# Moving the attention's weight loads and their split to the end of the scan, in a fused four-layer kernel

## The chip, the cores and the metric

The program runs on the 8 cores of one Trainium2 chip. Each core takes 2 of the 16 sequences and works alone; no core waits for another. The metric is the device time of the slowest core, in microseconds, and the figure given for a kernel is the median of several runs.

## The reference

Per sequence x is 256 tokens by 256 channels. Four layers follow each other, and each ends in a layer norm of the sum of its input and its output:

```python
# layer A's front: a selective scan with 16 states for each of 256 channels
x_dbl = einsum('bld,ed->ble', x, x_proj_w)            # delta_r (128), B (16), C (16)
delta = softplus(einsum('blr,dr->bld', delta_r, dt_proj_w) + dt_proj_b)
h = exp(delta * A) * h + (delta * x) * B              # over the 256 tokens, A = -exp(A_log)
x = layernorm(x + sum_n h[n] * C[n] + x * D)
# FFN 1: three weights made ternary, 1024 hidden units
x = layernorm(x + (silu(x @ wu.T) * (x @ wg.T)) @ wd.T)
# attention: 16 heads of 16, window of 64, softmax
q, k, v = x @ w_qkv.T
x = layernorm(x + attention(q, k, v) @ w_out.T)
# FFN 2: as FFN 1, with its weights as they are
x = layernorm(x + (silu(x @ w_gate.T) * (x @ w_up.T)) @ w_down.T)
```

## The kernel before

The work of each sequence (0 and 1) is cut into pieces with names such as `1.S.dA.15`: the sequence, the stage, the kind, and numbers. The stages are P (projections to delta, B and C), S (the scan, and the preparation of weights), A (first layer norm and FFN 1), B (attention) and C (FFN 2). The order in which each engine goes through its pieces is written out by hand in the table `ORDER_TEXT`, one list for TensorE (pe), ScalarE (act), VectorE (dve), GpSimd (pool) and the queue of DMA issues on SyncE (sp). Each engine runs its list strictly in order, and a piece begins with waits on semaphores for its inputs, so a piece that waits holds up all behind it on its engine.

The scan. For each of the 16 states ScalarE makes the decay factor `exp(delta * A)` into one of three PSUM banks (`dA`, line 729, two instructions of 128x255), and VectorE runs the recurrence over the tokens (`state`, line 857, one tensor_tensor_scan of 128x512). States go in pairs: `dbu` (line 479) multiplies in the rows of B, on VectorE or GpSimd; `prod` (line 489) multiplies by the rows of C, on GpSimd; `sum` (line 1044) adds a pair up on TensorE. The rows of B and C are loads of 256 KB each (`S.B`, `S.C`, line 635), spread from one row in memory over all 128 partitions, into three slots each. A load into a slot waits on the SyncE queue until the `dbu` or `prod` that used the slot last is done.

The weights of the attention. `0.S.weight.0` (line 597) loads `wqkvT` into `qkv_raw` (768 KB) and waits for nothing. `0.S.qkv` (line 762, ScalarE, 128x1536) copies it to `w_qkv_hi` in the shorter fp32r format, and `0.S.low` (line 511, VectorE) subtracts to get the rest. `0.S.weight.1` loads `w_out` (256 KB), and `0.S.weight.2` to `0.S.weight.4` load the three weights of FFN 2, 1024 KB each.

```python
elif kind == "qkv":
    act.wait_ge(s_load[4], 16)
    act.activation(w_qkv_hi[:], qkv_raw[:], ACT.Copy).then_inc(s_qkv, 1)
```

`w_out` and the three weights of FFN 2 count on one semaphore, `s_load[3]`. The pieces `0.B.k` on TensorE (with `s_qkv` at 2) and the first `high2` of VectorE and ScalarE wait for it to reach 64.

FFN 1 of sequence 0 runs inside the scan of sequence 1. For each of its 8 blocks of 128 hidden units TensorE makes up and gate (`0.A.ffn.0.e`, line 1020); ScalarE makes the tanh (the same name, line 756); VectorE multiplies up in (line 908) and then the gate (`0.A.gate`, line 915). For each pair of blocks ScalarE makes the high part `h_hi` (`0.A.high`, line 441) and GpSimd the low part `h_lo` (`0.A.low.0` to `.2`, line 527); `0.A.low.3` is VectorE's. TensorE then multiplies both by `w_down` (`0.A.down`, line 1106). Behind this in TensorE's list stands `1.S.sum.7`, the last sum of sequence 1, from which its layer norm, and all of its later work, follow. At its list's corresponding place VectorE alternates the blocks with `1.S.state.13`, `.14` and `.15`: the two multiplies of blocks 4 and 5 and their gates stand between states 13 and 14, those of blocks 6 and 7 between 14 and 15.

Of the kernel before, what the change touches and what calls it, by code (L numbers as in the profile page):

```python
# [72 lines left out]
        0.P.bcproj 0.P.xproj 1.P.bcproj 0.P.abs 1.P.xproj 0.P.exp 0.P.ln 1.P.abs 0.S.dA.0 0.S.dA.1 0.S.dA.2  # L73
        0.S.du 1.P.relu 1.P.exp 1.P.ln 0.S.dA.3 0.S.dA.4 0.S.dA.5 0.S.dA.6 0.S.sizes.2 0.S.dA.7 0.S.dA.8
        0.S.dA.9 0.S.dA.10 0.S.dA.11 0.S.dA.12 0.S.dA.13 0.S.dA.14 0.S.dA.15 1.S.dA.0 1.S.du 1.S.dA.1
        0.S.qkv 1.S.dA.2 1.S.dA.3 0.S.sum 1.S.dA.4 1.S.dA.5 1.S.dA.6 1.S.dA.7 1.S.dA.8 1.S.dA.9 1.S.dA.10
        0.A.turn.0 1.S.dA.11 1.S.dA.12 0.A.ffn.0.0 0.A.ffn.0.1 1.S.dA.13 0.A.ffn.0.2 0.A.high.0 1.S.dA.14
        0.A.ffn.0.3 1.S.dA.15 0.A.ffn.0.4 0.A.high.1 0.A.ffn.0.5 0.A.ffn.0.6 0.A.high.2 0.A.ffn.0.7
        0.A.high.3 1.S.sum 0.B.turn.1 1.A.turn.0 1.S.high2.1 0.B.k 1.A.ffn.0.0 1.A.ffn.0.1 1.A.ffn.0.2
        1.A.ffn.0.3 1.A.high.0 1.A.ffn.0.4 1.A.ffn.0.5 1.A.high.1 0.B.q 1.A.high.2 1.A.ffn.0.6 1.A.ffn.0.7  # L80
        0.B.score.0.0 0.B.score.0.1 0.B.score.0.2 0.B.score.1.0 0.B.score.1.1 0.B.score.1.2 0.B.ptrans.0.0
        0.B.ptrans.0.2 0.B.ptrans.1.0 0.B.score.2.0 0.B.rd.0 0.B.ptrans.1.2 1.B.turn.1 0.B.score.2.1
        0.B.score.2.2 0.B.score.3.0 0.B.score.3.1 0.B.score.3.2 1.B.k 0.B.ptrans.2.0 0.B.ptrans.2.2
        0.B.ptrans.3.0 0.B.ptrans.3.2 1.B.q 0.B.rd.1 1.B.score.0.0 1.B.score.0.1 1.B.score.0.2 1.B.score.1.0
        1.B.score.1.1 1.B.ptrans.0.0 1.B.ptrans.0.2 1.B.ptrans.1.0 1.B.score.1.2 1.B.score.2.0 1.B.score.2.1
        1.B.ptrans.1.2 1.B.score.2.2 1.B.rd.0 1.B.score.3.0 1.B.score.3.1 1.B.score.3.2 1.B.ptrans.2.0
        0.C.turn.2 1.B.ptrans.2.2 1.B.ptrans.3.0 1.B.ptrans.3.2 0.C.ffn.1.0 1.B.rd.1 0.C.ffn.1.1 0.C.ffn.1.2
        0.C.ffn.1.3 0.C.high.0 0.C.ffn.1.4 0.C.ffn.1.5 0.C.ffn.1.6 0.C.ffn.1.7 1.C.turn.2 1.C.ffn.1.0
# [42 lines left out]
    """,  # L131
    "sp": """
        0.S.raw.0 0.P.rows 0.S.raw.1 0.S.B.0 0.S.B.1 0.S.C.0 1.P.rows 0.S.raw.2 0.S.C.1 0.S.B.2 0.S.B.3
        0.S.C.2 0.S.B.4 0.S.C.3 0.S.B.5 0.S.C.4 0.S.B.6 0.S.C.5 0.S.B.7 0.S.C.6 0.S.weight.0 0.S.C.7 1.S.B.0
        1.S.B.1 1.S.C.0 1.S.B.2 1.S.C.1 1.S.B.3 0.S.weight.1 1.S.C.2 1.S.C.3 1.S.B.4 1.S.B.5 1.S.C.4 1.S.B.6
        1.S.C.5 1.S.B.7 1.S.C.6 1.S.C.7 0.S.weight.2 0.S.weight.3 0.S.weight.4 0.C.store.1 1.C.store.0
        0.C.store.0 1.C.store.1
    """,
}

# [1087 lines left out]
```

## Time and profile before

| | |
|---|---|
| median of 3 runs | 218.53 us (217.46 to 218.66) |
| profiled execution, device time | 219.0 us |
| its span on the slowest core (core 7) | 217.3 us |
| spans of the eight cores | 214.7, 213.1, 213.3, 214.6, 213.0, 214.6, 214.4, 217.3 us |
| TensorE busy on core 7 | 166.6 us (77%) |
| VectorE | 162.0 us (75%) |
| GpSimd | 120.1 us (55%) |
| ScalarE | 116.4 us (54%) |
| DMA | 17.36 MB, of which 17.16 MB on SyncE's queue |

A span is the time from the first to the last instruction of one core. Shares are averages over stages with different limits: until some 100 us VectorE and GpSimd are almost always at work; from some 110 us to the end TensorE is. The rows further down are of core 7 unless their group says otherwise.

### The profile page before, as it was taken

The numbers are of one execution on the slowest core, as the hardware profiler recorded it, in microseconds if no ns is written. First come the engines' busy times: TensorE is split into PE (matmuls) and PEld (weight loads), VectorE is DVE, ScalarE is ACT, GpSimd is POOL, SyncE is SP. The second block draws the span as 40 slices with busy tenths as digits, with TensorE's granted clock in tenths as the row PEclk, the third lists the DMA queues.
The fourth block names the chain that finished last, engine by engine and source line by source line (L and its number), as shares of the span: only waits on it lengthen the run. The fifth ranks groups of instructions, "written<-read, shape, count | busy, mean of one in ns | idle before, by whom it ended". The sixth has DMA issues, their size and how long they took to land.

```text
span 217.3 us, 3113 instructions; the slowest of 8 cores (213.0 to 217.3 us)
## 1 busy us (share of the span) xinstructions
PE 166.6 (77%) x1014; PEld 126.4 (58%) x1014; DVE 162.0 (75%) x278; ACT 116.4 (54%) x318; POOL 120.1 (55%) x79
## 2 busy tenths in 40 slices
PE   7641104733946979977489999998999999999991
PEld 3220002311312437945289978796787998999991
DVE  0158979999998999997738997846786536794773
ACT  2178862316747356720165779984889651426400
POOL 7104399939899999990299595076610000124341
PEclk9995555895799799999959999999999999999999
DMA  4786981423986775991000000000000000000002
GB/s 100 245 222 133 286 145 38 121 88 68 263 190 153 173 143 91 241 301 71 3 0 2 0 5 0 0 3 0 0 3 2 3 0 2 0 3 0 3 24 72
DMA packets 10528, 17.36 MB, mean 80 GB/s; under 512 B 1360, under 2 KB 5136, under 8 KB 10512
## 3 DMA queue, kind: packets, MB, share of 16 engines
q1 hardware_dynamic: 10512, 17.16, 30.9%
q8 instruction: 8, 0.13, 0.3%
q14 instruction: 8, 0.07, 0.2%
HBM read 16.57 MB, written 0.59 MB: 79 GB/s over the span
## 4 chain that ended last, share of the span: by engine, by line
PE 44%; issue 14%; POOL 12%; DVE 11%; DMA 10%; ACT 4%; SPq 2%; POOLq 0%; DVEq 0%; ACTq 0%
PE ps L1020 22%; DMA bs<-bc_rows 6%; PE ps L1153 5%; PE ps L1106 4%; PE ps L1176 3%; DMA d_one<-Dskip 3%; POOL w_gate L506 2%; PE ps L1140 2%; POOL hs L489 2%; DVE hs L479 2%; PE ps L1142 2%; PE ps L1141 2%; DMA gate<-bc_rows 2%; POOL rstd L679 2%; PE ps L1178 2%
## 5 line engine op out<-in xcount | busy, mean ns | idle before, releaser
L729 ACT ACTIVATE ps<-delta,A_neg 128x255 f32<-128x255 f32 x64 | 27.7, 467 | 25.6 <-DVE hs L857 17.4
L1044 PE MATMUL ps<-hs,ident 128*128 128x512 f32 x48 | 26.4, 680 | 15.7 <-POOL hs L489 15.7
L679 POOL TENSOR_TENSOR rstd<-var_eps,half_neg 128x2 f32<-128x2 f32 (+1 forms) x10 | 6.9, 693 | 42.7 <-DVE var_eps L880 42.7
L857 DVE TENSOR_TENSOR_SCAN hs<-ps,hs 128x512 f32<-128x512 f32 x24 | 28.0, 1204 | 1.1 <-POOL hs L479 1.0
L1044 PEld LDWEIGHTS ps<-hs,ident 128*128 128x128 f32 x48 | 9.4, 212 | 26.9 <-issue 19.6
L790 ACT ACTIVATE P<-ps,nb 128x128 f32<-128x128 f32 (+1 forms) x64 | 24.2, 421 | 1.3 <-DVE nb L960 1.2
L489 POOL TENSOR_TENSOR hs<-hs,cs 128x1024 f32<-128x1024 f32 x8 | 20.8, 2596 | 1.3 <-DMA cs<-bc_rows 0.8
L908 DVE SCALAR_TENSOR_TENSOR th<-th,ps 128x256 f32<-128x256 f32 x32 | 13.0, 416 | 10.9 <-ACT gate L758 10.0
L538 POOL TENSOR_TENSOR Kx<-k_parts,head 128x1024 fp32r<-128x1024 f32 x8 | 15.1, 1892 | 5.3 <-PE ps L1142 3.5
L1044 PE MATMUL ps<-th,ident 128*128 128x512 f32 x16 | 9.6, 733 | 8.8 <-POOL th L489 8.8
L756 ACT ACTIVATE th<-ps 128x256 f32<-128x256 f32 x16 | 6.2, 384 | 17.5 <-PE ps L1020 17.5
L790 ACT ACTIVATION_READ_ACCUMULATOR P<-ps,nb 128x1 f32 x64 | 15.1, 236 | 0.0
L1106 PE MATMUL ps<-w_down,h_lo 128*128 128x256 f32 x48 | 13.7, 308 | 1.6 <-DVE h_lo L527 1.6
L960 DVE TENSOR_REDUCE nb<-ps 128x2 f32<-128x384 f32 (+1 forms) x24 | 13.4, 594 | 1.2 <-PE ps L1142 1.1
L1106 PE MATMUL ps<-w_down,h_hi 128*128 128x256 f32 x48 | 12.4, 281 | 0.0
L1176 PE MATMUL ps<-PT,Vz 128*32 128x256 f32 x64 | 12.3, 385 | 0.0
L567 POOL TENSOR_TENSOR h<-th,gate 128x512 f32<-128x512 f32 x4 | 5.3, 1325 | 12.5 <-DVE th L908 8.3
L1153 PE MATMUL ps<-ident,P 128*128 128x128 f32 x96 | 11.8, 273 | 0.1
L1140 PE MATMUL ps<-Kx,q_lo 128*128 128x384 f32 (+1 forms) x24 | 11.3, 472 | 0.5 <-DVE q_lo L941 0.5
L462 POOL TENSOR_TENSOR delta<-delta,du 128x512 f32<-128x512 f32 x2 | 2.5, 1264 | 16.0 <-ACT du L716 16.0
L1153 PEld LDWEIGHTS ps<-ident,P 128*128 128x128 f32 x96 | 10.8, 141 | 0.5 <-ACT P L790 0.3
L1044 PEld LDWEIGHTS ps<-th,ident 128*128 128x128 f32 x16 | 3.2, 223 | 13.2 <-POOL th L489 10.7
(175 smaller groups left out, 576.2 us busy)
## 6 DMA issues: line engine op xcount, KB each, us to landing
bs<-bc_rows SPq DMA_DIRECT2D x11, 256.0 KB, 5.6
cs<-bc_rows SPq DMA_DIRECT2D x11, 256.0 KB, 6.0
gate<-bc_rows SPq DMA_DIRECT2D x10, 256.0 KB, 5.2
w_raw<-wupT SPq DMA_DIRECT2D x1, 1024.0 KB, 7.6
w_raw<-wgateT SPq DMA_DIRECT2D x1, 1024.0 KB, 6.7
w_raw<-wdownT SPq DMA_DIRECT2D x1, 1024.0 KB, 13.2
w_gate<-wgT SPq DMA_DIRECT2D x1, 1024.0 KB, 9.6
w_up<-wuT SPq DMA_DIRECT2D x1, 1024.0 KB, 11.7
```

Source lines behind the costliest of these rows:

```text
L489: eng.tensor_tensor(hs_slots[g % STATES], hs_slots[g % STATES], cs[g % SLOTS][:].unsqueeze(2).broadcast_to([P, 2, DH, T]), ALU.mult).then_ ...
L538: eng.tensor_tensor(Kx[:, u % 2], k_parts[:, u].bitcast(F32).unsqueeze(1).broadcast_to([P, HU, T]), head[:].unsqueeze(2).broadcast_to([P, ...
L729: last = act.activation(dA[g % len(dA)][:, h, 1:], delta[j][:, h, 1:], ACT.Exp, scale=A_neg[:, h, i:i + 1])
L790: last = act.activation(dst, bank(j, "B", kind, u, b)[:, n * wid:(n + 1) * wid], ACT.Exp, bias=nb[:, u % 2, q, h:h + 1], accum_out=den[:, ...
L857: dve.tensor_tensor_scan(flat, dA[(j * NS + i) % len(dA)].rearrange("p h t -> p (h t)"), flat, 0.0, ALU.mult, ALU.add).then_inc(scn.sem, 1)
L960: dve.tensor_reduce(nb[:, u % 2, q, h0:h0 + n], bank(j, "B", kind, u, b)[:, :n * wid].rearrange("p (n w) -> p n w", n=n), AX.X, ALU.max, n ...
L1020: last = nc.tensor.matmul(dst, l, r, start=n == 0, stop=n == len(pairs) - 1)
L1044: last = nc.tensor.matmul(bankY[:], ident[:], hs_slots[(j * NP + n) % STATES][:, m] .rearrange("p h t -> p (h t)"), start=n == 0 and m == ...
L1106: last = nc.tensor.matmul(pb[:, 0:D], l, r, start=q == 0 and n == 0, stop=q == EK // 2 - 1 and n == len(terms) - 1)
L1140: nc.tensor.matmul(dst, q_lo[:, u, q0:q0 + P], k_, start=True, stop=False)
L1153: last = nc.tensor.transpose(pb[:, n * P:(n + 1) * P], x, ident[:])
L1176: nc.tensor.matmul(pb[rows, 0:T], Vz[:, 0, g * HG + h], PT0[:, u, m], start=n == 0, stop=False)
```

## The change

Only the order lists of ScalarE and SyncE change; no instruction is added, removed or altered.

- SyncE: `0.S.weight.0` stood between `0.S.C.6` and `0.S.C.7`, and `0.S.weight.1` between `1.S.B.3` and `1.S.C.2`. Both now stand behind `1.S.C.7`, the last load of rows, and ahead of `0.S.weight.2`.
- ScalarE: `0.S.qkv` stood between `1.S.dA.1` and `1.S.dA.2`. It now stands behind `1.S.dA.15`, the last decay factor, and ahead of `0.A.ffn.0.4`, the tanh of block 4.

```diff
     "act": """
...
         0.S.dA.9 0.S.dA.10 0.S.dA.11 0.S.dA.12 0.S.dA.13 0.S.dA.14 0.S.dA.15 1.S.dA.0 1.S.du 1.S.dA.1
-        0.S.qkv 1.S.dA.2 1.S.dA.3 0.S.sum 1.S.dA.4 1.S.dA.5 1.S.dA.6 1.S.dA.7 1.S.dA.8 1.S.dA.9 1.S.dA.10
-        0.A.turn.0 1.S.dA.11 1.S.dA.12 0.A.ffn.0.0 0.A.ffn.0.1 1.S.dA.13 0.A.ffn.0.2 0.A.high.0 1.S.dA.14
-        0.A.ffn.0.3 1.S.dA.15 0.A.ffn.0.4 0.A.high.1 0.A.ffn.0.5 0.A.ffn.0.6 0.A.high.2 0.A.ffn.0.7
-        0.A.high.3 1.S.sum 0.B.turn.1 1.A.turn.0 1.S.high2.1 0.B.k 1.A.ffn.0.0 1.A.ffn.0.1 1.A.ffn.0.2
...
+        1.S.dA.2 1.S.dA.3 0.S.sum 1.S.dA.4 1.S.dA.5 1.S.dA.6 1.S.dA.7 1.S.dA.8 1.S.dA.9 1.S.dA.10 0.A.turn.0
+        1.S.dA.11 1.S.dA.12 0.A.ffn.0.0 0.A.ffn.0.1 1.S.dA.13 0.A.ffn.0.2 0.A.high.0 1.S.dA.14 0.A.ffn.0.3
+        1.S.dA.15 0.S.qkv 0.A.ffn.0.4 0.A.high.1 0.A.ffn.0.5 0.A.ffn.0.6 0.A.high.2 0.A.ffn.0.7 0.A.high.3
+        1.S.sum 0.B.turn.1 1.A.turn.0 1.S.high2.1 0.B.k 1.A.ffn.0.0 1.A.ffn.0.1 1.A.ffn.0.2 1.A.ffn.0.3
...
     "sp": """
...
-        0.S.C.2 0.S.B.4 0.S.C.3 0.S.B.5 0.S.C.4 0.S.B.6 0.S.C.5 0.S.B.7 0.S.C.6 0.S.weight.0 0.S.C.7 1.S.B.0
-        1.S.B.1 1.S.C.0 1.S.B.2 1.S.C.1 1.S.B.3 0.S.weight.1 1.S.C.2 1.S.C.3 1.S.B.4 1.S.B.5 1.S.C.4 1.S.B.6
-        1.S.C.5 1.S.B.7 1.S.C.6 1.S.C.7 0.S.weight.2 0.S.weight.3 0.S.weight.4 0.C.store.1 1.C.store.0
-        0.C.store.0 1.C.store.1
+        0.S.C.2 0.S.B.4 0.S.C.3 0.S.B.5 0.S.C.4 0.S.B.6 0.S.C.5 0.S.B.7 0.S.C.6 0.S.C.7 1.S.B.0 1.S.B.1
+        1.S.C.0 1.S.B.2 1.S.C.1 1.S.B.3 1.S.C.2 1.S.C.3 1.S.B.4 1.S.B.5 1.S.C.4 1.S.B.6 1.S.C.5 1.S.B.7
+        1.S.C.6 1.S.C.7 0.S.weight.0 0.S.weight.1 0.S.weight.2 0.S.weight.3 0.S.weight.4 0.C.store.1
+        1.C.store.0 0.C.store.0 1.C.store.1
```

## Rows read from the trace of the kernel before

**Rows 1.** Spans of the cores, with the mean granted TensorE clock.

```profile
core 0: 214.7 us, clock 0.905
...
core 7: 217.3 us, clock 0.905
```

**Rows 2.** Chain that ended last: start us, us, what.

```profile
95.59 2.76 DVE h_lo L527
98.40 2.62 PE ps L1106 x20
...
109.55 11.11 PE ps L1020 x72
```

**Rows 3.** Timeline of the SyncE queue: issues of weight loads, start us, us.

```profile
52.93 0.43 SPq L597 DMA_DIRECT2D qkv_raw<-wqkvT  x1
...
84.85 0.43 SPq L597 DMA_DIRECT2D w_gate<-wgT  x1
```

**Rows 4.** DMA issues: count, KB each, us from issue to landing.

```profile
w_gate<-wgT SPq DMA_DIRECT2D x1, 1024.0 KB, 9.6
...
w_down<-wdT SPq DMA_DIRECT2D x1, 1024.0 KB, 14.4
qkv_raw<-wqkvT SPq DMA_DIRECT2D x1, 768.0 KB, 7.2
```

**Rows 5.** The same view, on core 1.

```profile
qkv_raw<-wqkvT SPq DMA_DIRECT2D x1, 768.0 KB, 6.0
```

**Rows 6.** Timeline of ScalarE: start us, us, what, [idle before, its releaser].

```profile
60.18 1.48 ACT L762 ACTIVATE w_qkv_hi<-qkv_raw 128x1536 fp32r<-128x1536 f32 x1 [0.24 <-DMA qkv_raw<-wqkvT]
61.57 0.85 ACT L729 ACTIVATE ps<-delta,A_neg 128x255 f32<-128x255 f32 x2
65.20 0.87 ACT L729 ACTIVATE ps<-delta,A_neg 128x255 f32<-128x255 f32 x2 [2.77 <-DVE hs L857]
...
89.22 0.45 ACT L756 ACTIVATE th<-ps,q_thr 128x256 f32<-128x256 f32 x1
89.57 0.62 ACT L441 ACTIVATE h_hi<-hid 128x512 fp32r<-128x512 f32 x1
90.09 0.46 ACT L756 ACTIVATE th<-ps,q_thr 128x256 f32<-128x256 f32 x1
```

**Rows 7.** Timeline of VectorE between states 13 and 14, and state 15.

```profile
90.39 0.73 DVE L908 SCALAR_TENSOR_TENSOR th<-th,ps 128x256 f32<-128x256 f32 x2
...
91.70 1.22 DVE L857 TENSOR_TENSOR_SCAN th<-ps,th 128x512 f32<-128x512 f32 x1
...
94.14 1.22 DVE L857 TENSOR_TENSOR_SCAN th<-ps,th 128x512 f32<-128x512 f32 x1
```

**Rows 8.** Timeline of GpSimd.

```profile
58.28 2.35 POOL L489 TENSOR_TENSOR hs<-hs,cs 128x1024 f32<-128x1024 f32 x1 [0.75 <-DMA cs<-bc_rows]
60.92 4.05 POOL L489 TENSOR_TENSOR th<-th,cs 128x1024 f32<-128x1024 f32 x1 [0.29 <-DMA cs<-bc_rows]
...
90.63 1.30 POOL L527 TENSOR_TENSOR h_lo<-hid,h_hi 128x512 fp32r<-128x512 f32 x1
...
94.21 1.28 POOL L527 TENSOR_TENSOR h_lo<-hid,h_hi 128x512 fp32r<-128x512 f32 x1
95.43 2.36 POOL L489 TENSOR_TENSOR th<-th,cs 128x1024 f32<-128x1024 f32 x1
```

**Rows 9.** Timeline of core 5: `h_lo` on VectorE, `prod.7` on GpSimd.

```profile
95.15 0.67 DVE L527 TENSOR_TENSOR h_lo<-hid,h_hi 128x512 fp32r<-128x512 f32 x1
...
95.30 2.76 POOL L489 TENSOR_TENSOR th<-th,cs 128x1024 f32<-128x1024 f32 x1 [0.29 <-DVE th L857]
```

**Rows 10.** Windows: from:to us, length, TensorE busy (x), granted clock, DMA share, GB/s.

```profile
94.00:99.00 5.00, 3.12 (x14) 1.00 0.84 289
102.70:107.90 5.20, 1.53 (x11) 0.99 0.00 0
107.90:114.60 6.70, 5.86 (x28) 0.50 0.01 2
```

More of the change, by code:

```diff
@@ L75 @@
         0.S.dA.9 0.S.dA.10 0.S.dA.11 0.S.dA.12 0.S.dA.13 0.S.dA.14 0.S.dA.15 1.S.dA.0 1.S.du 1.S.dA.1
-        0.S.qkv 1.S.dA.2 1.S.dA.3 0.S.sum 1.S.dA.4 1.S.dA.5 1.S.dA.6 1.S.dA.7 1.S.dA.8 1.S.dA.9 1.S.dA.10
-        0.A.turn.0 1.S.dA.11 1.S.dA.12 0.A.ffn.0.0 0.A.ffn.0.1 1.S.dA.13 0.A.ffn.0.2 0.A.high.0 1.S.dA.14
-        0.A.ffn.0.3 1.S.dA.15 0.A.ffn.0.4 0.A.high.1 0.A.ffn.0.5 0.A.ffn.0.6 0.A.high.2 0.A.ffn.0.7
-        0.A.high.3 1.S.sum 0.B.turn.1 1.A.turn.0 1.S.high2.1 0.B.k 1.A.ffn.0.0 1.A.ffn.0.1 1.A.ffn.0.2
[L80 to L85, printed above, removed]
+        1.S.dA.2 1.S.dA.3 0.S.sum 1.S.dA.4 1.S.dA.5 1.S.dA.6 1.S.dA.7 1.S.dA.8 1.S.dA.9 1.S.dA.10 0.A.turn.0
+        1.S.dA.11 1.S.dA.12 0.A.ffn.0.0 0.A.ffn.0.1 1.S.dA.13 0.A.ffn.0.2 0.A.high.0 1.S.dA.14 0.A.ffn.0.3
+        1.S.dA.15 0.S.qkv 0.A.ffn.0.4 0.A.high.1 0.A.ffn.0.5 0.A.ffn.0.6 0.A.high.2 0.A.ffn.0.7 0.A.high.3
+        1.S.sum 0.B.turn.1 1.A.turn.0 1.S.high2.1 0.B.k 1.A.ffn.0.0 1.A.ffn.0.1 1.A.ffn.0.2 1.A.ffn.0.3
+        1.A.high.0 1.A.ffn.0.4 1.A.ffn.0.5 1.A.high.1 0.B.q 1.A.high.2 1.A.ffn.0.6 1.A.ffn.0.7 0.B.score.0.0
+        0.B.score.0.1 0.B.score.0.2 0.B.score.1.0 0.B.score.1.1 0.B.score.1.2 0.B.ptrans.0.0 0.B.ptrans.0.2
+        0.B.ptrans.1.0 0.B.score.2.0 0.B.rd.0 0.B.ptrans.1.2 1.B.turn.1 0.B.score.2.1 0.B.score.2.2
+        0.B.score.3.0 0.B.score.3.1 0.B.score.3.2 1.B.k 0.B.ptrans.2.0 0.B.ptrans.2.2 0.B.ptrans.3.0
+        0.B.ptrans.3.2 1.B.q 0.B.rd.1 1.B.score.0.0 1.B.score.0.1 1.B.score.0.2 1.B.score.1.0 1.B.score.1.1
+        1.B.ptrans.0.0 1.B.ptrans.0.2 1.B.ptrans.1.0 1.B.score.1.2 1.B.score.2.0 1.B.score.2.1
         1.B.ptrans.1.2 1.B.score.2.2 1.B.rd.0 1.B.score.3.0 1.B.score.3.1 1.B.score.3.2 1.B.ptrans.2.0
```

## The prediction, made before the changed kernel was run

> **What bounds the kernel now.** I read the spans of the cores first [rows 1]. Core 7 sets the time, and it is 2.6 us longer than core 0, so I ask what it alone has. The chain of waits comes second [rows 2]. The reader is to see one step in it, a VectorE `h_lo` of 2.76 us, then the 20 multiplies by `w_down`, then from 109.55 us TensorE almost without a break: 72 multiplies in one piece, and on like this to the end of the attention and FFN 2. Whatever delays sequence 1's last sum and the end of sequence 0's FFN 1 is therefore paid in full. The timelines of the four engines and of the SyncE queue come third, since the change moves two list entries and the question is what waits behind each.
>
> Core 7's extra time has a place. Its `h_lo` takes 2.75 us and core 5's takes 0.67 [rows 2, 9]. On core 7 GpSimd's `prod.7` had begun at 95.43, just before [rows 8]; on core 5 it was VectorE that came first, and `prod.7` took 2.76 instead of 2.36 us [rows 8, 9]. So the two don't run together, and whoever comes second waits: 2.1 us lost on core 7. The Trainium skill (SBUF — State Buffer, section Who interferes with whom) says it so: a VectorE instruction with two SBUF inputs and a GpSimd instruction that reads SBUF share one port, and the first holds it for the whole instruction. By that rule the loser ends 2.36 us behind the other's start, and the trace agrees.
>
> **The change, part by part.**
>
> 1. ScalarE loses the split at 60.18 (1.48 us) [rows 6]. What gets earlier is the decay factor at 61.57, and the next one waits 2.77 us for VectorE's scan anyway [rows 6]. Worth nothing; I bound it by 0 and 1.48 us and take 0.
>
> 2. The load of 768 KB leaves the queue at 52.93 [rows 3], ahead of the rows for `0.S.C.7`. On core 7 GpSimd waited 0.75 and 0.29 us for rows of C there [rows 8]. The second product can't start before VectorE's state 15, and it already meets the long preparation of `w_down` on VectorE (4.05 instead of 2.35 us), so little of this can come through. The bounds are 0 and 1.04 us; I take 0.4 on core 7, as the cores where GpSimd didn't wait there are the shorter ones anyway, and 0 on these. `w_out` (256 KB) leaves too; its place has slack on all sides: 0.
>
> 3. The load now goes out where `w_gate` of FFN 2 goes out today, at 84.85, right behind `1.S.C.7` [rows 3]. When does it land? At its old place, also right behind a load of C, it took 7.2 us on core 7 and 6.0 on core 1 [rows 4, 5]. At the new place the 1024 KB of `w_gate` took 9.6 us; `w_down`, 2048 KB behind and issued 1.27 us later, landed at 100.5, so these loads go in order at about 3.0 us for 1024 KB, and 768 KB would have taken 9.6 - 0.75 = 8.9 us. Bounds 6.0 and 9.6; I take 8.0, between 7.2 and 8.9. It lands at 84.85 + 8.0 = 92.85.
>
> 4. ScalarE's last decay factor ends at about 89.25, and the tanh of block 4 followed at 89.22 with no wait [rows 6]. Now the split stands between: it starts at 92.9, takes 1.48, and the next instruction overlaps its end by 0.09 as at 61.57 [rows 6], so the tanh of block 4 starts at 94.3, or 5.1 us later. 3.6 us of this is the wait, 1.4 the split itself.
>
> 5. Who waits for the tanh? VectorE has nothing else in its list between state 13 and the multiplies of blocks 4 and 5. The tanh of block 5 starts 0.87 behind that of block 4 [rows 6], ends 0.46 later, and with 0.05 for the signal VectorE's second multiply starts 1.38 behind block 4's tanh. From there to state 14 it was 91.70 - 90.39 - 0.33 (the first of the two) = 0.98 us [rows 7]. State 14 starts at 94.3 + 1.38 + 0.98 = 96.66 instead of 91.70. The delay is **5.0 us**; with the bounds of the landing it is 3.0 to 6.6. State 15 (94.14) and all behind it move alike, since on ScalarE blocks 6 and 7 follow at the same distances. `prod.7`, the last sum and sequence 1's norm hang on state 15, the last part of FFN 1 on the gates: both branches move by 5.0, and nothing late in between could absorb it, as neither engine waits for a third thing there.
>
> 6. The meeting of `h_lo` and `prod.7` on core 7. GpSimd's three `h_lo` parts now follow ScalarE's high parts. `low.1` starts once `high.1` ends: 0.35 + 0.62 behind the tanh, with the signal 1.05, at 95.35. `low.2` started 3.58 behind `low.1` [rows 8]: 98.93 to 100.21. VectorE wants the port at 95.28 + 5.0 = 100.28, and `prod.7` can't start before state 15 ends and has signalled, about 100.45. So VectorE should come first on every core, and core 7 gets its 2.1 us back. The order has a margin of 0.1 to 0.2 us.
>
> 7. TensorE's clock. From 94 to 99 us it was granted in full with TensorE busy 3.12 of 5.0 us; after 102.7 to 107.9, busy 1.53 of 5.2, it stood at half, 1.2 instead of 2.4 GHz, for the next 6.7 us [rows 10]. The new stall leaves TensorE idle from about 94.1 to 96.7 and again from 97.7 to 99.1, which resembles the second window more than the first. If the clock falls, the 20 multiplies of 2.62 us take 4.5 (1.9 more), and the last sum also loses 1.2 us at most (four matmuls, 1.9 us now). Bounds 0 and 3.1 us; I take 1.0, since `prod.7` ends only about when the 20 do and hides a part.
>
> 8. The other weights. In front of `w_down` of FFN 2 there are now 1024 KB more, 3.0 us: it lands at 103.5 instead of 100.5. Who reads or awaits it are `0.B.k`, at 109.55 [rows 2], and the copies behind sequence 1's norm, in the 2 us ahead of that; all of them come 5.0 later. Hidden, with some 8 us to spare.
>
> **The sum.** Core 7: 217.3 - 2.1 - 0.4 + 5.0 + 1.0 = 220.8 us. Core 0: 214.7 + 5.0 + 1.0 = 220.7. Around the span lie 219.0 - 217.3 = 1.7 us, so **222.5 us**. The profiled execution is 0.5 us above the median of 218.53. I take nothing off for that: the cores come out alike, so it no longer matters whether one of them loses the port in a given run. That is 1.8% slower.
>
> **The rivals.**
>
> - *The load lands early.* As on core 1, 6.0 us: delay 3.0, no loss of clock. 214.7 + 3.0 + 1.7 = 219.4, and with core 7's share 219.6. For it: the old landings of this load, 6.0 and 7.2 [rows 4, 5]. Against: the slowest of eight cores counts, and the 9.6 us at the very place [rows 4].
> - *No wait, a small gain.* The split is covered: the load has landed by 89.3, 4.4 us after its issue. Then the tanh comes at 90.7, the delay is 1.4, and core 7 gets back 2.1 and 0.4: 216.2 + 1.7 = 217.9 us; with all of the 1.04 us of part 2 it is 217.3, faster. It turns into a gain where the delay is under 2.0, a landing within 5.0 us. Against it stand all the rows on this load, 6.0 us and up. The Trainium skill (DMA: Bandwidth & Descriptors, section Anatomy of one DMA — SWDGE (gpsimd) path) gives 2.0 us plus the bytes at 436 GB/s, an estimate of 3.8 us here, which would be this rival; the trace had 7.2, though on another kind of queue.
> - *The port is lost, or the clock falls in full.* `low.2` is a bit late, `prod.7` starts ahead of `h_lo` on some core: 2.1 us more, 224.6. The clock at its upper bound gives the same, 222.5 + 2.1 = 224.6. For it: 0.1 to 0.2 us of margin on eight cores, and the idle TensorE. Against: `prod.7` needs one signal more than `h_lo`.
> - *The load shares with those behind it.* If the five loads go side by side and not in order, the split waits for nearly all: 14.4 + 3.0 = 17.4 us, a delay of 14.4, 232 us. Against: today's three land 3 us apart.
>
> **How the numbers follow.** Forecast 0.57, early 0.14, no wait 0.05, port or clock 0.21, sharing 0.03. The range leaves out the sharing, the no-wait case, and the outer halves of the early and the port cases: 219.7 to 224.9. A measurement tells 0.5% (1.1 us) from no change. Faster than 217.4: 0.02. Within: the rest of no wait and the lower part of early, 0.06. Slower than 219.6: 0.92.
>
> **What would show it.** Right: ScalarE idle about 3.6 us ahead of line 762, released by the DMA; state 14 about 5 us behind state 13's end plus its old distance; `h_lo` on VectorE 0.67 us on all cores; no core far behind the others. Wrong: line 762 with no idle before it (step 3), states 14 and 15 at their old times (step 5), an `h_lo` of 2.7 us (step 6), a clock of 1.0 through 98 to 106 us with downs of 2.6 us (step 7 at its lower bound), or rows of C that land more than 1 us earlier and pull the whole scan (step 2).

## The result: 4.1% slower, where 1.8% had been forecast

The changed kernel takes 227.09 us (median of 4 runs, 226.54 to 228.17) where the kernel before takes 218.33 us: a ratio of 1.041, 95% interval 1.036 to 1.047. In some executions the cores of one half of the chip show a lower granted clock and the time is up to some 5% longer (238.98 us in one later run of the changed kernel); medians below include such runs, ratios leave them out. The forecast was 222.5 us, with a range up to 224.9. The direction and the place were forecast, the size was not, and the time lies outside the range.

Spans of the cores of the profiled execution (228.17 us), which answer to [rows 1]:

```profile
core 0: 220.2 us, clock 0.899
...
core 6: 226.4 us, clock 0.887
core 7: 220.5 us, clock 0.899
```

Core 7, on which the forecast was worked out, came within 0.3 us of it (220.8), and this is luck: its stall was 3.9 us where 5.0 had been forecast, and the stretch from state 15 to the copy of the last sum took 8.10 us where the forecast amounts to 7.5; the last stretch was 0.2 us longer too. And it is not the slowest now; core 6 is, by 6 us. The page of core 6, its busy time and the clock in 40 slices:

```profile
PE 169.6 (75%) x1014; PEld 127.7 (56%) x1014; DVE 159.6 (71%) x278; ACT 116.5 (51%) x318; POOL 120.9 (53%) x79
...
PEclk9975555796799799985985999999999999999999
```

The work is the same to within 3 us on each engine. What has grown is time in which engines stand still. In its second half the clock row (here of core 6) has two dips where that of the kernel before (its slowest core, 7) has one:

```profile
PEclk9995555895799799999959999999999999999999
```

Slices 18 and 19 (96 to 108 us) are new, 21 and 22 are the old dip ahead of the attention. Core 6's SyncE queue, the answer to [rows 3] (start us, us):

```profile
86.83 0.32 SPq L635 DMA_DIRECT2D cs<-bc_rows  x1
87.19 1.09 SPq L597 DMA_DIRECT2D qkv_raw<-wqkvT  x1
88.32 0.47 SPq L597 DMA_DIRECT2D w_out<-woutT  x1
88.84 0.86 SPq L597 DMA_DIRECT2D w_gate<-wgT  x1
```

and its landings (last column), the answer to [rows 4]:

```profile
w_gate<-wgT SPq DMA_DIRECT2D x1, 1024.0 KB, 13.1
...
qkv_raw<-wqkvT SPq DMA_DIRECT2D x1, 768.0 KB, 10.8
```

On core 7 the same load took 6.9 us:

```profile
qkv_raw<-wqkvT SPq DMA_DIRECT2D x1, 768.0 KB, 6.9
```

ScalarE of core 6, the answer to [rows 6]. The last decay factor ends at 91.6; then it is idle for 6.41 us until the load lands, and the tanh of block 4 comes behind the split:

```profile
90.73 0.87 ACT L729 ACTIVATE ps<-delta,A_neg 128x255 f32<-128x255 f32 x2 [0.18 <-DVE hs L857]
98.01 1.48 ACT L762 ACTIVATE w_qkv_hi<-qkv_raw 128x1536 fp32r<-128x1536 f32 x1 [6.41 <-DMA qkv_raw<-wqkvT]
99.40 0.46 ACT L756 ACTIVATE th<-ps,q_thr 128x256 f32<-128x256 f32 x1
```

VectorE of core 6, the answer to [rows 7]. State 13, then 7.08 us idle for the tanh, states 14 and 15, and `h_lo`:

```profile
91.59 1.22 DVE L857 TENSOR_TENSOR_SCAN hs<-ps,hs 128x512 f32<-128x512 f32 x1
99.89 0.42 DVE L908 SCALAR_TENSOR_TENSOR th<-th,ps 128x256 f32<-128x256 f32 x1 [7.08 <-ACT th L756]
...
101.77 1.22 DVE L857 TENSOR_TENSOR_SCAN th<-ps,th 128x512 f32<-128x512 f32 x1
...
104.21 1.22 DVE L857 TENSOR_TENSOR_SCAN th<-ps,th 128x512 f32<-128x512 f32 x1
105.38 0.69 DVE L527 TENSOR_TENSOR h_lo<-hid,h_hi 128x512 fp32r<-128x512 f32 x1
```

From state 13 to state 14 it is 101.77 - 91.59 = 10.18 us; on every core of the kernel before it was 2.44.

**Where the time is, core by core.** Both kernels were profiled three times (the second and third time as two of the experiments below). Four distances, read from the timelines of each core, make up its span, with 2.44 us from state 14 to 15 and 114.5 us behind the copy of the last sum (line 735); on every core the sum fits the span to within 0.5 us. "Start" is VectorE's first sum of weight sizes (line 500), from the core's first instruction. Means over the eight cores, us:

| | start | start to state 13 | state 13 to 14 | state 15 to copy of last sum | mean span | slowest span |
|---|---|---|---|---|---|---|
| before | 13.4, 13.8, 14.2 | 75.1, 75.3, 75.2 | 2.44, 2.44, 2.44 | 6.7, 6.4, 7.3 | 214.4, 214.8, 215.8 | 217.3, 216.3, 218.3 |
| changed | 14.1, 14.3, 13.6 | 75.0, 75.0, 75.1 | 8.3, 8.9, 8.5 | 7.9, 7.8, 7.9 | 222.3, 222.8, 222.1 | 226.4, 226.1, 224.5 |

The mean core loses 7.4 us: 6.1 in the stall, 1.1 behind state 15, 0.2 in the start and 0.2 behind the copy, and it gains 0.2 ahead of state 13. The slowest core loses 8.4.

### The profile page after: what moved, and what is told of

Same layout as the page of the kernel before. It is cut to its first block, busy times and chain, and to the rows that moved or that the text cites. A ratio compares the mean times of both kernels' runs of the same rounds, so it can differ in the third digit from the quotient of the medians.

```text
span 226.4 us, 3113 instructions; the slowest of 8 cores (220.2 to 226.4 us)
## 1 busy us (share of the span) xinstructions
PE 169.6 (75%) x1014; PEld 127.7 (56%) x1014; DVE 159.6 (71%) x278; ACT 116.5 (51%) x318; POOL 120.9 (53%) x79
## 4 chain that ended last, share of the span: by engine, by line
PE 48%; POOL 19%; issue 12%; DVE 10%; ACT 5%; DMA 3%; SPq 1%; POOLq 0%; DVEq 0%; ACTq 0%
PE ps L1020 22%; POOL hs L489 6%; PE ps L1044 6%; PE ps L1153 5%; POOL th L489 4%; PE ps L1106 4%; PE ps L1176 3%; DMA d_one<-Dskip 3%; POOL w_gate L506 2%; PE ps L1140 2%; PE ps L1142 2%; PE ps L1141 2%; DVE hs L479 2%; POOL hs L479 2%; POOL rstd L679 2%
## 5 line engine op out<-in xcount | busy, mean ns | idle before, releaser
L1044 PE MATMUL ps<-hs,ident 128*128 128x512 f32 x48 | 27.5, 704 | 15.3 <-POOL hs L489 15.2
L960 DVE TENSOR_REDUCE nb<-ps 128x2 f32<-128x384 f32 (+1 forms) x24 | 13.4, 594 | 1.2 <-PE ps L1142 1.1
L1106 PEld LDWEIGHTS ps<-w_down,h_lo 128*128 128x128 f32 x48 | 9.6, 200 | 7.9 <-issue 7.9
L527 POOL TENSOR_TENSOR h_lo<-hid,h_hi 128x512 fp32r<-128x512 f32 x6 | 7.7, 1282 | 10.8 <-ACT h_hi L441 10.4
L1106 PE MATMUL ps<-w_down,h_hi 128*128 128x256 f32 x48 | 13.0, 292 | 0.0
L567 POOL TENSOR_TENSOR h<-th,gate 128x512 f32<-128x512 f32 x4 | 5.3, 1324 | 12.5 <-DVE th L908 8.3
```

The costliest lines, as they stand in the source:

```text
L960: dve.tensor_reduce(nb[:, u % 2, q, h0:h0 + n], bank(j, "B", kind, u, b)[:, :n * wid].rearrange("p (n w) -> p n w", n=n), AX.X, ALU.max, n ...
L1044: last = nc.tensor.matmul(bankY[:], ident[:], hs_slots[(j * NP + n) % STATES][:, m] .rearrange("p h t -> p (h t)"), start=n == 0 and m == ...
L1106: last = nc.tensor.matmul(pb[:, 0:D], l, r, start=q == 0 and n == 0, stop=q == EK // 2 - 1 and n == len(terms) - 1)
```

## The experiments

Each ratio is to the kernel before on the same chip in the same session, with its 95% interval. The diffs are against the changed kernel, but for the first. In the four sessions the kernel before took 219.76, 218.31, 218.41 and 217.22 us.

**ScalarE's half alone.** In the list `act` alone `0.S.qkv` moves; SyncE's list is that of before.

```diff
-        0.S.qkv 1.S.dA.2 1.S.dA.3 0.S.sum ...
+        ... 1.S.dA.15 0.S.qkv 0.A.ffn.0.4 ...
```

> ScalarE's half of the change alone: the split stands behind the last decay factor, the loads stay at their old places, so it finds its data there. Theory (the wait for the load is the cost): no idle before the split, the tanh of block 4 comes 1.4 us later, VectorE's state 14 about 1.4 us later than before, every core some 1.4 us longer, and the core that lost the shared port before may win it back; 217.5 to 219.9 us. Rival (the split's place itself is the cost, because it pushes both engines out of step): 223 us or more with no wait for a load.

Measured: 220.58 us, ratio 1.005 (1.002 to 1.008), or 1.0 us. ScalarE (the first two rows) and VectorE (the last two) of core 5:

```profile
88.92 1.48 ACT L762 ACTIVATE w_qkv_hi<-qkv_raw 128x1536 fp32r<-128x1536 f32 x1
90.30 0.45 ACT L756 ACTIVATE th<-ps,q_thr 128x256 f32<-128x256 f32 x1
```

```profile
88.96 1.22 DVE L857 TENSOR_TENSOR_SCAN hs<-ps,hs 128x512 f32<-128x512 f32 x1
92.66 1.22 DVE L857 TENSOR_TENSOR_SCAN th<-ps,th 128x512 f32<-128x512 f32 x1
```

No idle time stands ahead of the split on any core, and on core 5 states 13 and 14 are 3.70 us apart: 1.26 more than before, the split without the wait. The absolute range was missed because the kernel before was slower on this chip too; the ratio is what the theory asks for, and the rival is out.

**SyncE's half alone.** The loads go out late as in the changed kernel; the split stands where ScalarE was idle.

```diff
-        ... 1.S.dA.15 0.S.qkv 0.A.ffn.0.4 ... 0.A.ffn.0.7 0.A.high.3
+        ... 1.S.dA.15 0.A.ffn.0.4 ... 0.A.ffn.0.7 0.A.high.3 0.S.qkv
```

> SyncE's half of the change alone: both loads go out behind the last row load, as in the changed kernel, but the split stands behind ScalarE's last high part of FFN 1, where ScalarE had nothing to do for 5 to 8 us. Theory: the late load costs nothing in itself; it still takes 7 to 11 us to land, the split runs at 95 to 97 us, and the time is that of before, 216.5 to 218.7 us. Rival (the late loads hurt by themselves, by delaying the row loads or the weights of FFN 2): 220 us or more with the split off the path.

Measured: 219.37 us, ratio 0.998 (0.993 to 1.002). State 14 is 2.44 us behind state 13 on all cores, while the load lands after 6.3 to 10.5 us, as late as in the changed kernel. On core 4 it landed 10.1 us after its issue at 87.18, and the split shows no wait:

```profile
96.57 0.63 ACT L441 ACTIVATE h_hi<-hid 128x512 fp32r<-128x512 f32 x1 [1.35 <-DVE hid L915]
97.27 1.49 ACT L762 ACTIVATE w_qkv_hi<-qkv_raw 128x1536 fp32r<-128x1536 f32 x1
102.86 0.60 ACT L735 ACTIVATE r_ch<-ps 128x512 f32<-128x512 f32 x1 [4.11 <-PE ps L1044]
```

(The load on core 4 landed just as ScalarE came to the split.) The time is above the absolute range for the same reason as before. The late loads alone cost nothing. The two halves cost 1.0 and nothing each alone, and 9 us together: the cost is the wait that arises between them.

**Holding the other loads back until the load has landed.**

```diff
                     n = at[0]
+                    if n == 1:
+                        sp_.wait_ge(s_load[4], 16)
                     dst, w = weights[n]
```

> The changed kernel, but the four loads behind the attention's weights are issued only once these have landed. Theory A (the load is slow because 3.25 MB go out behind it on all eight cores): it lands in 6 to 7.5 us on every core instead of 6.9 to 10.8, the wait shrinks by up to 3 us on the slow cores, 222 to 224 us. Rival B (it is slow whatever follows it): landings stay at 7 to 11 us and the time at 226 to 228 us.

Measured: 225.91 us, ratio 1.031 (1.022 to 1.039). The load lands after 6.8 to 9.3 us, mean 8.2, and state 14 comes 5.1 us late in the mean. This is between the two theories, and it leaves open which of the two holds: on its own core nothing follows the load, but the loads of a core that was earlier can still run beside it.

**Nothing behind the load on any core.** The same place, but the wait is for the copy of sequence 1's last sum.

```diff
                     n = at[0]
+                    if n == 1:
+                        yc.wait(sp_, SEQS - 1, 1)
                     dst, w = weights[n]
```

> The changed kernel, but w_out and the three weights of FFN 2 are issued only when sequence 1's last sum has been copied, so that on no core anything follows the attention's load while it is under way. Theory A (what follows on all cores takes its bandwidth): it lands in 6 to 7.5 us everywhere, state 14 comes 3 to 4.5 us late. Rival B (eight cores asking for the same 768 KB at once are enough): 7 to 9.5 us, as when the other loads were held back only until it had landed. The total tells nothing, since the attention then waits for the late weights; 226 to 236 us.

Measured: landings of 5.8 to 8.8 us, mean 7.1, and state 14 comes 2.3 to 5.8 us late (3.9 in the mean); 235.95 us, with the attention waiting for its weights. Six cores landed after 5.8 to 7.6 us, near theory A, and cores 4 and 5 after 8.8 and 8.7, in the rival's range.

With the 3.25 MB behind it on each core the load takes 9.0, 9.65 and 9.3 us in the mean of the three profiles of the changed kernel; with them held back until it has landed 8.2; with nothing 7.1. The six profiles with the loads directly behind it lie between 9.0 and 9.9. The traces show the traffic itself. The last column of a window from issue to landing is what the core's DMA engines moved, in GB/s; here core 6 of the changed kernel, and cores 6 and 4 with nothing behind the load (from:to us, length, TensorE busy, clock, DMA share, GB/s):

```profile
87.19:97.99 10.80, 8.25 (x49) 1.00 0.76 159
```

```profile
83.85:89.65 5.80, 5.80 (x41) 1.00 0.62 181
```

```profile
83.54:92.34 8.80, 8.26 (x49) 1.00 0.71 119
```

Length times rate is 1.72 million bytes in the first window and 1.05 million in the other two. The load and the 256 KB row load ahead of it are 1.05 million bytes together. So on core 6 of the changed kernel 0.67 million bytes of the later loads went through before this one had landed. On the 24 cores of its three profiles it is 0.3 to 1.0 million, and none on the sixteen of the two kernels that hold them back. (That 7.1 us is also what the load took at its old place, 6.8, 7.3 and 7.3, is chance: there some 0.45 million bytes of row loads went through with it.)

Even so 5.8 us stand beside 8.8 with the same bytes. What goes with this is the neighbour core. Take the cores two by two (0 and 1, 2 and 3, 4 and 5, 6 and 7), each with the time of its issue from its own first instruction. In this run cores 4 and 5 issued at the same time, 83.54 us, and landed after 8.8 and 8.7; in the other pairs the issues were 1.7 to 2.7 us apart, and the landings are 5.8 to 7.6. Over the ten profiles with the load near the end of the scan, the core of a pair that issued first had the shorter landing in 35 of 40 pairs, and the closer the two issues, the longer the mean landing of both (a correlation of -0.82 within kernels of like traffic, where the next best of the 105 ways to pair eight cores gives -0.57). In the changed kernel and the three others with all the loads directly behind, pairs under 1 us apart took 9.0 to 10.4 us in the mean of the two, pairs over 1.5 us apart 8.0 to 9.7. At like distances the traffic still counts: pairs 1.7 to 2.2 us apart took 8.65 to 9.5 us with the loads behind, 6.7 and 6.8 without. This was read from the traces afterwards and no run set the distance of two issues; what the two cores of a pair share, the traces do not show.

**The load some 6.5 us earlier.** It goes out behind sequence 1's last load of B, `w_out` behind the last row load, the split stays where the changed kernel has it.

```diff
-        1.S.C.5 1.S.B.7 1.S.C.6 1.S.C.7 0.S.weight.0 0.S.weight.1 ...
+        1.S.C.5 1.S.B.7 0.S.weight.0 1.S.C.6 1.S.C.7 0.S.weight.1 ...
```

> The changed kernel with one entry moved: the load of the attention's weights goes out behind sequence 1's last load of B rows, 7 us earlier; the split stays behind the last decay factor. Theory (what counts is the time between issue and split, which is 12 us here instead of 6): no idle or under 0.5 us ahead of the split, state 14 some 1.2 to 1.5 us later than before instead of 4 to 8, no loss of clock; ratio 1.003 to 1.009 of before, as with the load at its old place. Rival (these loads collide with the row loads and the split still waits): 1.02 or more.

Measured: 219.41 us, ratio 1.005 (1.002 to 1.008); no idle ahead of the split on any core, states 13 and 14 are 3.69 us apart in the mean, although the load took 7.8 to 9.7 us. From its issue to the split it is 10.9 us here (11.2 on one core); in the changed kernel ScalarE stood at the split 4.4 to 4.8 us behind the issue. On five cores GpSimd waited 0.3 to 1.2 us for its last rows of B, which the rival feared, but state 13 kept its 74.9 us behind the start. One list entry of SyncE takes nearly all of the loss back, and what is left is the split itself.

**The same, with the split in ScalarE's idle time.**

```diff
-        1.S.C.5 1.S.B.7 1.S.C.6 1.S.C.7 0.S.weight.0 0.S.weight.1 ...
+        1.S.C.5 1.S.B.7 0.S.weight.0 1.S.C.6 1.S.C.7 0.S.weight.1 ...
-        ... 1.S.dA.15 0.S.qkv 0.A.ffn.0.4 ... 0.A.ffn.0.7 0.A.high.3
+        ... 1.S.dA.15 0.A.ffn.0.4 ... 0.A.ffn.0.7 0.A.high.3 0.S.qkv
```

> A version between the two: the load of the attention's weights goes out behind sequence 1's last load of B rows, 7 us earlier than in the changed kernel, w_out behind the last row load, and the split stands behind ScalarE's last high part of FFN 1, where ScalarE was idle. Theory: no engine waits for it, state 14 keeps its old distance of 2.44 us from state 13, and the time is that of before, ratio 0.992 to 1.002. Rival (768 KB in front of the last two loads of C delays the last products): GpSimd waits for rows of C ahead of its last two products, ratio 1.005 or more.

Measured: 218.59 us, ratio 1.003 (1.000 to 1.006). No engine waits for it, GpSimd waits for no rows ahead of its last products, state 14 keeps its 2.44 us, and the copy of the last sum its 6.4. It is not faster than the kernel before, and no version here is: SyncE's half alone, at 0.998, holds 1 within its interval. SyncE's list is the same in this kernel and the one before it, yet the load took 7.0 us here and 8.8 there in the mean. The issues of the two cores of a pair were 1.8 to 2.8 us apart here, and 0.6 to 0.9 in three of the four pairs there, which fits what was said of neighbours.

**Keeping TensorE's clock up, in the wrong place and in the right one.** The first attempt put 20 matmuls of zeros ahead of `1.S.sum.6`.

```diff
+                    if (j, n) == (1, 6):
+                        for _ in range(20):
+                            nc.tensor.matmul(bankY[:], warm[:, 0:P], warm[:], start=False, stop=False)
                     ch.wait(pe, j, n + 1)
```

> The changed kernel with 20 bf16 matmuls of zeros, 128x512, added into the sum's bank ahead of the last sum but one, so that TensorE is busy for some 4 us of its stall. Theory (half clock in the stall costs 1.1 to 2.9 us between state 15 and the copy of the sum): the granted clock stays at 1.0 through the multiplies by w_down and the last sum, this distance falls from about 7.9 to about 6.5 us, and the time to 225 to 226 us. Rival (that distance is longer because the multiplies by w_down have bunched up, whatever the clock): the clock stays up and the distance stays within 0.4 us of 7.9; 227 us.

Measured: 231.32 us, ratio 1.054 (1.046 to 1.062), and a miss of design. In the list the first part of `0.A.down` stands ahead of this place, and it too waits: core 6 of the changed kernel shows it.

```profile
93.56 1.88 PE L1044 MATMUL ps<-hs,ident 128*128 128x512 f32 x4
102.00 0.55 PE L1106 MATMUL ps<-w_down,h_lo 128*128 128x256 f32 x1 [6.57 <-DVE hid L915]
```

That part takes PSUM bank 3, which holds block 5 until its gate is applied. The zeros therefore ran behind the stall. On core 6 they took 5.0 us, and from state 15 to the copy of the last sum it is 11.4 us in the mean where the changed kernel has 7.9. The second attempt puts 16 of them right behind `1.S.sum.5`:

```diff
                     last.then_inc(ys.sem, 1)
+                    if (j, n) == (1, 5):
+                        for _ in range(16):
+                            nc.tensor.matmul(bankY[:], warm[:, 0:P], warm[:], start=False, stop=False)
```

> The changed kernel with 16 bf16 matmuls of zeros, 128x512, right behind the last sum but two, which is where TensorE's stall begins (the earlier kernel of this kind had them behind the stall and measured nothing of it). Theory (half clock): granted clock 1.0 from there to the copy of the last sum, the distance from state 15 to that copy falls from about 7.9 to 6.4 to 6.9 us, and the time is 1 to 1.5 us under the changed kernel's on this chip. Rival (bunched multiplies by w_down, whatever the clock): the distance stays at 7.5 us or more, the time within 0.4 us of the changed kernel's.

Measured: 226.58 us, ratio 1.041 (1.035 to 1.047), beside 227.58 us and 1.041 for the changed kernel in the same session. Core 7 in both (columns as above), first with the zeros, then without:

```profile
99.00:101.00 2.00, 0.13 (x1) 1.00 1.03 295
101.00:103.00 2.00, 1.20 (x8) 1.00 1.01 266
103.00:105.00 2.00, 1.90 (x5) 1.00 1.02 364
```

```profile
99.00:101.00 2.00, 0.56 (x2) 0.78 0.96 332
101.00:103.00 2.00, 1.94 (x8) 0.50 0.96 340
103.00:105.00 2.00, 2.00 (x3) 0.50 1.04 347
```

With the zeros the clock stays at 2.4 GHz on core 7, and from state 15 to the copy of the last sum it is 6.57 us in the mean, 6.45 to 6.48 on seven cores; without them 7.82. On core 5, the eighth, the clock fell all the same (granted 0.54 from 99 to 101 us), and it is 7.32 us. So half clock costs some 1.25 to 1.4 us there, and the bunched multiplies, the rival, next to nothing. In the time of the slowest core the forecast 1 to 1.5 us do not show: the two ratios are the same.

**The changed kernel and the kernel before, again.**

> The changed kernel itself, for comparison with the others on the same chip. Theory (cores whose scan starts late find the memory taken, so that the slowest core has both the latest start and one of the longest landings): the load lands after 7 to 11 us, later on the cores that start later, state 14 comes 4 to 8 us late on every core, and the time is 1.035 to 1.05 of before. Rival (the first measurement had an unlucky start): 1.03 or less.

> The changed kernel, profiled a third time on the same chip. The sum of four distances of each core (start, start to state 13, state 13 to 14, state 15 to the copy of the last sum) plus 2.4 and 114.5 us gives its span to within 0.3 us; state 14 comes 4 to 8 us late; the load lands after 7 to 11 us; 226 to 229 us.

> The kernel before, profiled once more, to see whether its cores too start their scans at scattered times. Theory (the late start of the slowest core has nothing to do with the change): VectorE's first sum of weight sizes starts anywhere from 12 to 17 us after the core's first instruction, and the slowest core is either the one that starts last or one that loses the shared port; 217 to 219.5 us. Rival (the change causes the late starts): all cores within 12 to 14.5 us, as in the first profile.

> The kernel before, profiled a third time, for the scatter of its cores' starts. If late starts come by chance, a core that starts its sums of weight sizes later than 15 us may show here too, as it did in eight of ten profiles of other kernels, and the distance from that start to state 13 lies between 74.9 and 76 us; if they hang on the change, all eight stay under 15. 217 to 220 us.

Measured: 227.58 us with a ratio of 1.041 (1.035 to 1.047), and 226.21 us; the kernel before, 218.44 us and 220.07 us. The distances stand in the table above. In the second profile of the changed kernel the load landed after 8.5 to 10.2 us and state 14 came 5.0 to 7.2 us late; the slowest core, 7, had the latest start, but a landing of 9.6, which is the middle. That the slowest core has both the latest start and one of the longest landings thus held in the first profile and, by less, in the third (14.6 and 10.2 us), not in the second. The starts of the kernel before are 12.1 to 14.3, 12.6 to 14.9 and 12.5 to 15.7 us. Those of the changed kernel are 12.8 to 16.7, 12.9 to 16.4 and 12.6 to 14.6. A start over 15 us thus comes in the kernel before too, and one profile of the changed kernel has none; nothing that the lists do differently comes before 51 us. That the late starts are chance is therefore likely, but with three profiles each the small difference of the means (0.2 us) stays open. In the third profile of the kernel before, three cores lost the shared port; in the second none did, and the time was the usual one. Core 7 of the third:

```profile
94.97 2.88 DVE L527 TENSOR_TENSOR h_lo<-hid,h_hi 128x512 fp32r<-128x512 f32 x1
```

## Why the prediction was wrong, step by step

- **Steps 1 and 8 (ScalarE's gap, the other weights): right.** Neither shows. On core 6 the last weight of FFN 2 landed near 107.6, and the first instruction behind a wait for it, VectorE's copy for FFN 2 (line 441), came at 116.7.
- **Step 2 (relief of the row loads): right in direction, too large.** Start to state 13 fell by 0.2 us on the mean core. On core 7 it fell from 75.26 to 74.91 us in the first profile, 0.35 where 0.4 was taken, but that agreement is luck: in the other two profiles of the changed kernel core 7 had 75.3.
- **Step 3 (the landing): the step that failed.** The forecast took 8.0 us and an upper bound of 9.6 for 768 KB. Measured were 6.9 to 10.8, with a mean of 9.3 over 24 landings. The prediction's own working gave 8.9 from [rows 4], but 8.0 was taken, halfway to the 7.2 of the old place. The 8.9 came from a load with 2 MB behind it; here 3.25 MB followed, and step 3 counted traffic behind a load as nothing ("these loads go in order"). They do land in order, but 0.3 to 1.0 million bytes of the later ones go through before the first has landed, and with nothing behind it the load took 7.1 us instead of 9.3. That is one profile of the kernel with nothing behind, and the distances of neighbours differ too; at like distances the difference is 2 us or more. Worse, one value was used for all cores while the slowest sets the time. The trace of before had the pattern: `w_gate` took 7.3 to 7.6 us on the three cores that started first (1, 2 and 4) and 9.1 to 10.0 on the five that started later, among them the neighbours of these three (0, 3 and 5, at 9.5 to 10.0). The Trainium skill (DMA: Bandwidth & Descriptors, section Anatomy of one DMA — SWDGE (gpsimd) path) has a fit, for loads issued by GpSimd, that gives an estimated 3.8 us. Nothing in these runs, where SyncE issues, came near: the quickest landing of this load is 5.8 us.
- **Steps 4 and 5 (the split, and who waits for the tanh): right.** The split without a wait cost 1.26 us (1.4 forecast). The stall on VectorE is the landing's excess one for one: core 7's landing of 6.9 gave 3.86 us, core 6's of 10.8 gave 7.74.
- **Step 6 (the shared port): right in mechanism.** `h_lo` took 0.69 us on all 24 core profiles of the changed kernel, where the kernel before had lost the port on one, none and three of eight cores. `h_lo` took 2.75 to 2.88 us where it lost. The Trainium skill's rule (SBUF — State Buffer, section Who interferes with whom) is that the second fully waits, and this agrees. The prediction puts the loser's end 2.36 us behind the winner's start; by [rows 2] and [rows 8] that is when the winner ends (97.79), and `h_lo` ended at 98.35, another 0.56 us later.
- **Step 7 (the clock): right in mechanism, too small.** 1.0 us was taken, of bounds 0 and 3.1; the means of the three profiles are 1.4 to 1.5 us over the 6.4 without loss of clock or port, and 1.8 on the slowest cores; with the clock kept up, 1.25 of it went away. The idle time was misread: the first part of `0.A.down` was taken to run at once, but it waits for the bank of block 5, so TensorE stood still from 95.4 to 102.0 on core 6 and not for 2.6 us.
- **The sum: the second failure.** It gave core 7 its 2.1 us back and took core 0's 214.7 as the floor under all others. But the slowest core of the kernel before needs no lost port: the second profile's slowest, at 216.3 us without one, had the latest start of its eight (14.9 us) and lost 1.0 us more to rows that landed late. What a lost port no longer costs, the late starter does, and it also starts its load late.

The three slowest cores of the changed kernel average 225.7 us, 4.9 above the 220.8 of the sum: 1.85 from the landing (9.29 us between states 13 and 14, less 2.44, is 6.85 for 5.0), 0.8 from the clock, 1.9 from the start (15.9 us for core 7's 14.0), 0.3 from the row loads.

Among the rivals, the early landing of 6.0 us held on no core (the three nearest, in the first profile, took 6.9 to 7.5), and the cover without a wait on none. The loads did not go side by side in full: on core 6 `w_gate` landed at 101.9, 3.9 us behind the attention's weights. But they did share in part, as the bytes above show, and that part is what the prediction had at nothing. The rival without a wait had a slip of its own: its 217.3 us for core 7 leaves out core 0, which would have stood at 214.7 + 1.4 + 1.7 = 217.8.

## What to carry to other kernels

- A load and the instruction that waits for it are one decision: each half of this change alone cost at most 1 us, both together 9. Read the time between the issue and the first waiting instruction, and compare it with the longest landing on any core, not with a middle one: here it was 4.4 us against 10.8, and 10.9 us were enough.
- An in-order engine with time to spare later in its list (ScalarE waits 5.6 us for the last sum in the kernel before) is a free place for such a piece; the same split of 1.5 us cost nothing there.
- With one metric for eight cores, a forecast must be made for the core that starts last and loads last; giving back a loss of today's slowest core only helps down to the next one, and that one changes from run to run.

## What the runs showed of the hardware that had not been expected

- The same 768 KB, right behind a row load, took from 5.8 us to 10.8 us to land, longer with more loads behind it on its core (mean 7.1 us with nothing, 9.3 with 3.25 MB) and longer when the neighbour core issued the same load within a microsecond. With SyncE's list the same in two kernels the mean moved from 7.0 to 8.8 us.
- The time from a core's first instruction to its first sum of weight sizes scatters between 12.1 and 16.7 us among cores that run the same program, and it is carried to the end of the span.
- 16 matmuls of zeros (3.6 us) at the head of a stall kept TensorE at 2.4 GHz on seven of eight cores, on core 7 through the 4 us behind them in which it was busy for 1.3 us; without them the clock there stood at 1.2 GHz when the work came back.
